# Attention and experts, 64 pairs on one core: the later weights prepared behind the second pair's V

### Which function is being tuned?

```python
mod = (silu(c) @ wmod).reshape(8, 6, 1, 256)
sa, ca, ga, sb, cb, gb = (mod[:, m] for m in range(6))
ga, gb = (sign(g) * maximum(abs(g), 0.25) for g in (ga, gb))
h = layernorm(x) * (1 + ca) + sa
q, k, v = (segments of 128 rows, 16 heads of 16, of h @ W + b)
out = attn(q, k, v)                       # softmax within each segment
for n in (s - 1, s + 1, s - 2, s + 2):    # where that segment exists
    out += 0.25 * attn(q, k[n][::4], v[n][::4])
x = x + ga * (out @ Wo + bo)
h = layernorm(x) * (1 + cb) + sb
# top two of 8 experts by h @ gate_w, each silu(h @ Wu) * (h @ Wv) @ Wo
x = x + gb * experts(h)
```

### Which lines change?

The later weights, the second modulations, the gates, the sums' constant columns and the constant rows of KS for slots 0 and 1 are made at the end of step -2, and those rows for slots 2 and 3 at the end of step -1. The first modulation is copied before the weights of Q, K and V are made. The second modulations use other PSUM banks and stand at slot 6. GpSimd clears the constant rows in steps -2 and -1 rather than -4 and -2, and ScalarE writes its last two near rows one by one in those steps. The waits follow.

```diff
-QKV_READY = 8
-MODS_READY = 10
+MODS_READY = 5
+QKV_READY = 10
 WEIGHTS_READY = 14
+OTHERS_READY = 29
 SETUP_V = 31
...
                 if pair == 1 and n == 0:
                     sp.wait_ge(setup_v, WEIGHTS_READY)
                 if pair == 2 and n == 0:
-                    sp.wait_ge(setup_v, SETUP_V)
+                    sp.wait_ge(setup_v, OTHERS_READY)
...
             def scores_for_max(p, u, t):
                 i, j = divmod(t, HP)
-                if t == 0 and p == 0:
-                    pe.wait_ge(setup_v, SETUP_V)
...
             def scores_for_exp(p, u, t):
                 i, j = divmod(t, HP)
                 if t == 0 and p == 0:
+                    pe.wait_ge(setup_v, SETUP_V)
...
-                    if t == 2 and p == -2:
+                    if t == 6 and p == -2:
                         pe.wait_ge(const_in, 16 * CONST_LOADS)
                         modulations(False)
                         gate_rows()
...
             def qk_copy(p, n):
+                if p == 0:
+                    act.wait_ge(setup_v, QKV_READY)
...
-                    if t == 15 and p == -3:
-                        for near in range(2, 4):
-                            near_rows(near)
+                    if t == 2 and p in (-2, -1):
+                        near_rows(p + 4)
...
-            def own_rows():
-                dve.wait_ge(setup_p, SETUP_P)
-                for u in range(RING):
+            def own_rows(first):
+                dve.wait_ge(setup_p, SETUP_P if first else SETUP_P - 1)
+                for u in range(first, first + 2):
...
-                    if t == 15 and p == -3:
+                    if t == 15 and p == -2:
                         other_weights()
-                    if t == 15 and p == -2:
                         dve.wait_ge(setup_t, 3)
                         modulations(False)
                         gate_rows()
-                        own_rows()
                         block_sums()
+                        own_rows(0)
+                        assert setup[0] == OTHERS_READY
+                    if t == 15 and p == -1:
+                        own_rows(2)
                         assert setup[0] == SETUP_V
...
             norm1_stats(0, 0)
             norm1(0, 0)
-            qkv_weights()
             dve.wait_ge(setup_t, 1)
             modulations(True)
             assert setup[0] == MODS_READY
+            qkv_weights()
             run_steps(dve, step)
...
-                    if t == 7 and p in (-4, -2):
-                        pool.wait_ge(*((rs1_done, 1) if p == -4 else (qk_split, 4)))
-                        clear_own_rows(p + 4)
-                        pool.wait_ge(setup_p, SETUP_P if p == -2 else SETUP_P - 1)
+                    if t == 2 and p in (-2, -1):
+                        pool.wait_ge(h_split, p + 4)
+                        clear_own_rows(2 * p + 4)
+                        pool.wait_ge(setup_p, SETUP_P if p == -1 else SETUP_P - 1)
```

More of the change, by code:

```diff
@@ L486, in modulations @@
                             col = m * DIM + k * P
-                            mm = nc.tensor.matmul(ps_m[0][:, at:at + batches], mods[:, kk, col:col + P],
+                            mm = nc.tensor.matmul(ps_o[0][:, at:at + batches], mods[:, kk, col:col + P],
                                                   sT_c[:, kk, :], start=(kk == 0), stop=(kk == CH - 1))
@@ L493, in gate_rows @@
                     for kk in range(CH):
-                        mm = nc.tensor.matmul(ps_m[1][0:batches, n * DIM:(n + 1) * DIM], sT_c[:, kk, :],
+                        mm = nc.tensor.matmul(ps_o[1][0:batches, n * DIM:(n + 1) * DIM], sT_c[:, kk, :],
                                               mods[:, kk, m * DIM:(m + 1) * DIM],
@@ L962, in modulations @@
                     setup_inc(nc.vector.tensor_scalar(modT[:, n * half:(n + 1) * half],
-                                                      ps_m[0][:, n * half:(n + 1) * half],
+                                                      ps_o[0][:, n * half:(n + 1) * half],
                                                       1.0 if n % 2 == 0 else 0.0, None, ALU.add))
@@ L976, in gate_rows @@
                 raw = gates8[:, 0:2 * DIM]
-                setup_inc(nc.vector.tensor_copy(raw, ps_m[1][0:batches, :]))
+                setup_inc(nc.vector.tensor_copy(raw, ps_o[1][0:batches, :]))
                 setup_inc(nc.vector.tensor_scalar(gtmp[:, 0, :], raw, 0.25, None, ALU.max))
```

### What does the profiler show before the change?

One profiled execution on the slowest core, in us unless ns is written; L12 is line 12 of the kernel. 1 busy time (PEld: TensorE's weight loads), 2 busy tenths in 40 slices (PEclk: granted clock), 3 DMA queues, 4 the chain that ended last, 5 costly groups with the idle time before them and its releaser, 6 DMA issues.

```text
span 2521.6 us, 69335 instructions
## 1 busy us (share of the span) xinstructions
PE 2440.2 (97%) x25064; PEld 2178.7 (86%) x25064; DVE 2110.6 (84%) x5471; ACT 1650.2 (65%) x3559; POOL 1225.6 (49%) x1233
## 2 busy tenths in 40 slices
PE   3799999999999999999999999999999999999997
PEld 2688988988988898898898898898889889889886
DVE  5568888888888888888888888888888888888884
ACT  3456666666766676666666676666666666666652
POOL 5234554554554554555455455455455455545432
PEclk8679999999999999999999999999999999999998
DMA  8535446446535545644644654554554554464410
GB/s 156 76 58 100 75 84 101 79 78 102 85 77 96 89 78 91 99 73 86 100 76 82 102 79 80 100 87 77 94 89 80 89 98 75 85 101 77 73 40 24
DMA packets 226866, 213.69 MB, mean 85 GB/s; under 512 B 47184, under 2 KB 217816, under 8 KB 226528
## 3 DMA queue, kind: packets, MB, share of 16 engines
q1 hardware_dynamic: 226528, 209.26, 49.5%
HBM read 80.90 MB, written 22.37 MB: 41 GB/s over the span
## 4 chain that ended last, share of the span: by engine, by line
PE 94%; DVE 1%; issue 1%; POOL 1%; SPq 1%; ACT 1%; DMA 1%; POOLq 0%; DVEq 0%; ACTq 0%
PE ps_o L688 18%; PE ps_d L471 14%; PE ps_d L472 12%; PE ps_d L473 12%; PE ps_o L699 6%; PE ps_s L668 5%; PE ps_m L650 5%; PE ps_s L670 4%; PE ps_m L652 4%; PE ps_d L611 3%; PE ps_d L551 3%; PE ps_o L706 2%; PE ps_o L692 2%; PE ps_d L603 2%; PE ps_d L582 1%
## 5 line engine op out<-in xcount | busy, mean ns | idle before, releaser
L1043 DVE TENSOR_REDUCE mx<-ps_m 128x16 f32<-128x512 f32 x1024 | 698.1, 683 | 64.5 <-PE ps_m L652 59.3
L820 ACT ACTIVATE probs<-ps_s 128x512 f32<-128x512 f32 x1024 | 592.8, 592 | 155.4 <-PE ps_s L670 152.3
L688 PE MATMUL ps_o<-v_blk,probs 128*128 128x68 f32 x4096 | 660.7, 279 | 1.7 <-DVE o_grp L1061 0.9
L688 PEld LDWEIGHTS ps_o<-v_blk,probs 128*128 128x128 f32 x4096 | 555.2, 194 | 2.4 <-issue 1.1
L650 PE MATMUL ps_m<-KS,QS 96*128 96x128 bf16 x2048 | 345.9, 222 | 26.0 <-ACT KD L802 24.4
L668 PE MATMUL ps_s<-QS,KS 106*128 106x128 bf16 x2048 | 349.3, 224 | 8.2 <-DMA QS<-mT 8.2
L1289 POOL TENSOR_TENSOR s_act<-s_act,wexp 128x512 f32<-128x512 f32 x128 | 133.5, 1043 | 442.5 <-DVE wexp L1126 281.6
L652 PE MATMUL ps_m<-KD,QS 96*128 96x128 bf16 x2048 | 341.5, 220 | 0.0
L670 PE MATMUL ps_s<-QS,KD 106*128 106x128 bf16 x2048 | 341.1, 220 | 0.0
L668 PEld LDWEIGHTS ps_s<-QS,KS 106*128 106x128 bf16 x2048 | 190.5, 100 | 101.0 <-issue 90.0
L1061 DVE TENSOR_TENSOR o_grp<-ps_o,rsum 128x320 f32<-128x320 f32 x512 | 251.6, 491 | 17.5
(11 more groups left out here) (139 smaller groups left out, 6541.3 us busy)
## 6 DMA issues: line engine op xcount, KB each, us to landing
QS<-parts SPq DMA_DIRECT2D x384, 128.0 KB, 4.7
KS<-parts SPq DMA_DIRECT2D x384, 128.0 KB, 6.3
gates<-g_scr SPq DMA_DIRECT2D x64, 384.0 KB, 3.7
v_dil<-v_scr SPq DMA_DIRECT2D x256, 68.0 KB
x_in<-in_L_attn_x_dram SPq DMA_DIRECT2D x64, 256.0 KB, 4.2
x_res<-in_L_attn_x_dram SPq DMA_DIRECT2D x64, 256.0 KB, 2.7
out_dram<-x_res SPq DMA_DIRECT2D x64, 256.0 KB, 4.6
QS<-mT SPq DMA_DIRECT2D x256, 20.0 KB
```

Source lines behind the costliest of these rows:

```text
L688: mm = nc.tensor.matmul(bank[:, at:at + 4 * VW], pr[:, 1, :], v_blk[:, i, k * HP + j, :, :].rearrange("p g w -> p (g w)"), start=True, sto ...
L820: nc.scalar.activation(probs[:, t % PROBS, :, :, :].rearrange("p k n q -> p (k n q)"), ps_s[t % 2][:, :], ACT.Exp).then_inc(exp_done, 1)
L1043: nc.vector.tensor_reduce(mx[:, i, j, :, :].rearrange("p k s -> p (k s)"), ps_m[t % 2][:, :].rearrange("p (s n) -> p s n", n=ND), AX_X, AL ...
```

### How fast was the old version?

| | |
|---|---|
| time, median of 3 runs | 2523.13 us (2521.34 to 2523.75) |
| the profiled execution's own time | 2523.38 us |
| its span in the profile | 2521.6 us |
| TensorE matmul busy | 2440.2 us (97%) |
| VectorE busy | 2110.6 us (84%) |
| ScalarE busy | 1650.2 us (65%) |
| GpSimd busy | 1225.6 us (49%) |
| TensorE, share of the chain that ended last | 94% |

### Did it help?

Run time stayed within half a per cent, up by 0.26%.

| | before | after |
|---|---|---|
| time, median of 11 runs | 2522.27 us (2515.57 to 2524.21) | 2528.96 us (2520.48 to 2531.76) |
| ratio to before | | 1.0026, 95% interval 1.0018 to 1.0035 |
| the profiled execution's own time | 2523.38 us | 2528.78 us |
| its span in the profile | 2521.6 us | 2526.9 us |
| TensorE matmul busy | 2440.2 us (97%) | 2442.6 us (97%) |

The kernel became 6.7 us slower by the medians, 4.5 to 8.8 by the interval, and 5.4 by the two profiled executions. No engine works noticeably longer; the page shows the loss in none of its shares. It lies in the first 100 us.

A forecast was written before the change was run, and what follows sets the result against it. The prediction took a chain through stagings, DMA and GpSimd to bound the first 93 us, with TensorE 97% busy behind it. Pair 1's Q copies starting later gave 2523.1 + 4.4 = 2527.5 us, range 2522.5 to 2530.5.

The forecast's parts named there:

- a chain of staging, DMA and GpSimd: First 93 us: nothing saturates TensorE; stagings, DMA and GpSimd set when the pairs start to flow.
- a shift there reaches the end whole: Behind the first 93 us TensorE is 97% busy, so a shift in them moves the end time in full.
- the weights become the wait of those copies: Pair 1's Q copies must wait for the later weights, staged in the same buffer, and start about 4.5 us later.
- The sum: Whole kernel: 2523.1 + 4.4 = 2527.5 us, 0.17% more.
- The input was taken to land at 39.2: Third pair's input, ahead of its normalisation: lands at 39.2 us, where before it landed at 40.4.
- Statistics, V copy and normalisation: Steps between the third pair's input landing and the later weights: they add 3.0 us.
- The weights were taken as 8.7 us: Making the later weights behind the third pair's normalisation: 8.7 us, then pair 1's Q copies start at about 50.9.
- The rival in which the splits of pair 1 stretch them to 10 us: Input lands at 40.4, GpSimd's splits stretch the later weights to 10 us; copies start at 53.4, time 2530.
- The rival that the earlier Q copies bring the input to 35 us: Third pair's input lands at 35 us; the kernel gains and loses nothing, about 2523 us.
- the load can hardly come sooner: Third pair's input load: DMA engines full meanwhile (share 1.12), first with zero pads, then with pair 0's Q copies.
- What the change gains at the start: First two pairs: pair 0 some 5 us and pair 1's projections nearly 10 us earlier.

### Why was the prediction right, and where it was off?

The main cause: VectorE's making of the later weights (`other_weights()` in the diff) was moved behind the normalisation of the third pair, whose input lands only at 39 us. Those weights lie staged in QS, and the Q copies of pair 1, the DMAs that write pair 1's part of QS, can't overwrite it before the weights are made. These copies started at 51.53 us instead of 46.35. The kernel before with only that call moved took 2528.37 us against 2520.89 (ratio 1.0025, interval 1.0015 to 1.0036), and the changed kernel with only that call put back took 2520.94 (0.9998, 0.9989 to 1.0008).

- That a chain of staging, DMA and GpSimd sets the first 93 us, and that a shift there reaches the end whole, held. In the profiles the copies of pair 1 moved by 5.18 us, the first scores for the exponentials by 5.14 and the span by 5.3.
- That the weights become the wait of those copies held: SyncE stood 12.6 us for the last low part of the weights.
- The sum met the measured times in all its terms but one, in part by luck. The input was taken to land at 39.2, a figure given without a working, and landed at 38.96. Statistics, V copy and normalisation were taken as 3.0 us and took 3.69, because GpSimd's split of pair 1's Q began at 41.11, just ahead of the normalisation, and stretched it from 0.73 to 1.55. So the copies started at 51.53 and not at 50.9. (These terms give 4.5 us; the sum carried 4.4.)
- The weights were taken as 8.7 us and took 8.71, and that is luck too: the 8.7 had been measured where GpSimd's split of pair 0 slowed VectorE's casts, a meeting that the change removes, and its split of pair 1 slowed them as much in the new place. With the input loaded early they took 7.46 us, and 7.45 with the call put back, since there VectorE's casts began first. The rival in which the splits of pair 1 stretch them to 10 us and the time is 2530 thus named a meeting that came about, but counted it on top of a price that held one already.
- The forecast was 4.4 us more, 0.17%, with the greatest chance (0.52) on a change within 0.2% and 0.38 on a slower kernel. It was 0.26% slower, interval 0.18 to 0.35%, so a change beyond 0.2%, which had 0.38, is the likelier of the two. The time of 2528.96 lies in the range of 2522.5 to 2530.5. The two profiled executions differ by 5.4 us, the medians by 6.7: the profiled one of before took 1.1 us more than its median, that of after 0.2 less. The interval covers both.
- The rival that the earlier Q copies bring the input to 35 us, and the kernel then gains and loses nothing, did not come about by itself: pair 0's copies were issued from 25.45 rather than 29.27, but right behind two copies of 544 KB of zeros, and issuing six took 8.06 us instead of 4.81. So the load behind them was issued at 33.73, hardly before the 34.30 of the kernel before. Its price was right: with that load issued ahead of pair 0's Q copies and the rest of the change kept, the input landed at 33.99 and the kernel took 2520.09 us against 2520.89. The prediction had held that the load can hardly come sooner because the DMA engines are full. They were no less busy when it landed 5 us sooner (share 1.05 from 30 to 35 us, 1.02 in the changed kernel); what held the load was its place in the queue.
- What the change gains at the start, the projections of the first two pairs, was there and smaller than estimated: pair 0's projection started at 17.54 instead of 21.22 (3.7 us, 5 estimated) and pair 1's at 30.69 instead of 38.30 (7.6, nearly 10 estimated). The Q, K and V weights now waited 1.24 us for the bias of V to land, and GpSimd's low part of pair 0's input took 2.79 us beside them instead of 1.27. All of it ended in waits: pair 1's projection was done by 38 us, and its split could not begin before 41, since GpSimd has the third pair's standard deviations ahead of it.

### What carries over to other kernels?

When work is moved behind something else in an engine's order, look at what that something waits for: here a normalisation that seemed cheap carried the landing of a load with it, and every later reader of the moved work inherited it. A staging buffer shared with live data makes the conversion of what is staged part of the first transfers' path, however idle the engine is that does it. And look at a load's place among the issues of its queue: here one load issued 8 us earlier was worth as much as undoing the whole move.

### What did the runs show of the hardware?

Issuing a DMA can itself take several times as long as usual. This is the sync engine's part of the chain in the changed kernel, with one row for each of pair 0's first Q copies:

```profile
25.45 2.10 SPq L395
27.60 2.53 SPq L395
30.17 1.40 SPq L395
31.61 0.61 SPq L395
```

The first three issues took 1.40 to 2.53 us, the later ones 0.6. How busy the DMA engines are does not decide it: their share was 0.89 in the first of these issues and 1.15 while pair 0's six K copies were issued at 0.6 us each.

```profile
25.45:27.55 2.10, 0.63 (x4) 0.42 (x4) 0.04 (x1) 1.89 (x5) 1.15 (x1) 1.00 0.89 179
34.27:38.06 3.79, 3.79 (x25) 3.79 (x24) 0.00 (x0) 0.23 (x1) 0.00 (x0) 0.67 1.15 172
```

The slow issues stand right behind two copies of 544 KB, the zero pads, issued from 23.84 to 25.15, the second of which landed 8.2 us after its issue. Whatever stands there is slow: with the input's load issued first, the load took 2.19 us to issue and the Q copy behind it 2.29. In the kernel before, whose Q copies began 3.5 us after the pads, only one of six was slow (1.57). That the pads hold up what is issued behind them is what these starts suggest; no run moved the pads, and the reason is not shown.

Where VectorE and GpSimd met in these kernels, one waited for a whole instruction of the other. The weights' last subtraction on VectorE took 3.65 us in every kernel, and GpSimd's subtraction that began some 0.5 us after it, 1.15 us long alone, ended 1.00 to 1.02 us after it each time: at 37.03 against 36.03 in the kernel before, 52.36 against 51.36 in the changed one, 53.27 against 52.26 with the weights moved alone, 33.95 against 32.94 with the weights back and 45.85 against 44.83 with the input early. In the other order VectorE waits: its cast of 3072 elements took 1.76 us where it began first and 2.59 where GpSimd's subtraction had begun 0.23 us before it. The Trainium skill, SBUF — State Buffer, section "Who interferes with whom", says that whoever of the two issues first has the shared ports for the whole instruction and the other is fully blocked, and counts a VectorE instruction with two inputs in SBUF among those that meet GpSimd's reads; with that rule, the five ends of these subtractions agree.
